# A gated cross-attention and expert layer: the prologue without its repeated products, its small transfers regrouped, and the query loop unrolled with the first thresholds inside it

### What is the reference?

```python
def sparsemax(x):                      # sum of clip(x - tau, 0) is 1
    x = x - jnp.max(x, axis=-1, keepdims=True)
    zs = -jnp.sort(-x, axis=-1)
    rho = jnp.arange(1, x.shape[-1] + 1, dtype=x.dtype)
    cssv = jnp.cumsum(zs, axis=-1) - 1.0
    k = jnp.maximum(jnp.sum(zs > cssv / rho, axis=-1, keepdims=True), 1)
    tau = jnp.take_along_axis(cssv, k - 1, axis=-1) / k.astype(x.dtype)
    return jnp.clip(x - tau, 0.0)

def attention(q, k, v):                # 16 heads of 16
    qh, kh, vh = (_split_heads(a @ W + b) for a, W, b in ((q, Wq, bq), (k, Wk, bk), (v, Wv, bv)))
    attn = sparsemax(jnp.einsum('bhqd,bhkd->bhqk', qh, kh) * 16 ** -0.5)
    out = jnp.einsum('bhqk,bhkd->bhqd', attn, vh)
    return out.reshape(B, T, 256) @ Wo + bo

x = x + tanh(g_xattn) * attention(layernorm(x), ctx, ctx)
x = x + tanh(g_ffn) * experts(layernorm(x))   # 8 experts, top 1, 256 -> 1024 (gelu) -> 256, 384 rows each
```

### What was edited?

The twelve products of the identity with the constants ahead of the first small transposes are gone. The eight small transfers that TensorE and ScalarE waited for together are two groups, five and three; `sel` is issued between them and `neg32` last. On TensorE the product with `sel` is two parts around the covariance product, and its wait for `vs` comes ahead of them. On VectorE the statistics of `x` are taken in four places, and the value parts, the `bob`, `nega` and `negb` work are spread between the first norms. The query loop is unrolled over the chunks in order 0 to 15 (before: one of each block in turn), with two banks for the queries, two for the spread products and one for the variances; the thresholds of pieces 0, 1 and 2 are inside it, those of piece 3 in the first half of the attention. The first half waits for two pieces, the second for all four. GpSimd's copies of the values begin after the first value part.

```diff
+        q_bank = (S[0][:, 2 * 512:2 * 512 + D], S[0][:, 512:512 + D])
+        spread_bank = (S[1][:, 0:512], S[1][:, 512:2 * 512])
+        var_bank = S[1][0:2 * Q, 2 * 512:3 * 512]
...
-        def halves_of_chunks(eng, half):
+        def halves_of_chunks(eng, half, between=lambda: None):
             half(0, 0, 1, None)
+            between()
             half(1, 0, 0, 0)
...
-            gp.wait_ge(s_vc, 1)
             for t in range(NT):
                 g, h0 = t // KT, FIRST_HEAD[t % KT]
+                gp.wait_ge(s_vc, g + 1)
                 wide = lambda ap: ap[:, :, t, 0:3 * HW].rearrange("p b (h e) -> p b h e", e=HW)
...
                              (rows[2:4, :], bk_d.rearrange("(g p) -> g p", p=P)),
+                             (bvr[:], one(bv_d, D)),
                              (rw[:], rw_d),
-                             (b1r[:], b1_d.rearrange("e (f p) -> (e f) p", p=P)),
-                             (bvr[:], one(bv_d, D)),
-                             (gcol[:, 0:1], one(gx_d, 1).to_broadcast([P, 1])),
+                             (b1r[:], b1_d.rearrange("e (f p) -> (e f) p", p=P))):
+                act.dma_start(dst, src).then_inc(s_small, 16)
+            act.dma_start(sel[:], sel_d).then_inc(s_sel, 16)
+            for dst, src in ((gcol[:, 0:1], one(gx_d, 1).to_broadcast([P, 1])),
                              (gcol[:, 1:2], one(gf_d, 1).to_broadcast([P, 1])),
                              (bob[:], one(bo_d, D).to_broadcast([P, D]))):
-                act.dma_start(dst, src).then_inc(s_small, 16)
-            act.dma_start(sel[:], sel_d).then_inc(s_sel, 16)
-            act.dma_start(neg32[:], neg_d).then_inc(s_neg, 16)
+                act.dma_start(dst, src).then_inc(s_gates, 16)
             for g in range(DH):
                 act.dma_start(stage[g * Q:g * Q + HH, 0:W], neg_d[g * HH:(g + 1) * HH, :]).then_inc(s_neg, 16)
+            act.dma_start(neg32[:], neg_d).then_inc(s_neg, 16)
...
-            act.wait_ge(s_small, 16 * 8)
-            nc.scalar.activation(tg[:], gcol[:], ACT.Tanh).then_inc(s_tg, 1)
             act.wait_ge(s_vp, 1)
             nc.scalar.copy(vs[:].rearrange("l b d -> l (b d)"), S[1][0:L, 0:B * D]).then_inc(s_vs, 1)
+            act.wait_ge(s_cxT, 2)
+            nc.scalar.copy(kN.rearrange("l n d -> l (n d)"), X[1][0:L, :]).then_inc(s_cxc, 1)
+            act.wait_ge(s_gates, 16 * 3)
+            nc.scalar.activation(tg[:], gcol[:], ACT.Tanh).then_inc(s_tg, 1)
             act.wait_ge(s_var, 1)
             nc.scalar.activation(sd[:], mv[:, :, 1], ACT.Sqrt, bias=eps[:, 0:1]).then_inc(s_sd, 1)
-            act.wait_ge(s_cxT, 2)
-            nc.scalar.copy(kN.rearrange("l n d -> l (n d)"), X[1][0:L, :]).then_inc(s_cxc, 1)
...
-            for j in range(4):
...
+            def deviations(j):
                 act.wait_ge(s_varT, j + 1)
                 if j >= 1:
                     act.wait_ge(s_t0, j)
-                nc.scalar.activation(sdT, X[j % 2][0:2 * Q, :], ACT.Sqrt).then_inc(s_sdT, 1)
+                nc.scalar.activation(sdT, var_bank, ACT.Sqrt).then_inc(s_sdT, 1)
+            turned_input(0)
+            turned_input(1)
+            for c in range(NCH):
+                queries(c)
+                if c + 2 < NCH:
+                    turned_input(c + 2)
+                if c >= 6 and c % 4 == 2:
+                    deviations((c - 6) // 4)
...
                     relu(j, l, 4, 1)
                 if i is not None:
                     relu(i, f, 1, 0)
+                if first and f == 0:
+                    deviations(3)
                 if j is not None:
...
-            for k in range(4):
+            def measured_input(k):
                 dve.wait_ge(s_x[k], 16)
                 for c in range(4 * k, 4 * k + 4):
                     ins = nc.vector.bn_stats(stats[:, c, :], x[:, c, :])
-            link(ins)
-            norm_scales()
+                return ins
+            measured_input(0)
...
+            measured_input(1)
...
+            measured_input(2)
+            def values(g):
                 dve.wait_ge(s_sp, g + 1)
                 for b in range(B):
                     ins = nc.vector.tensor_tensor(
                         VB[:, b, g * KT:(g + 1) * KT, :].rearrange("p t (h d) -> p t h d", d=HD),
                         S[g][:, 0:KT * D].rearrange("p (t b h d) -> p t b h d", b=B, d=HD, h=HH)[:, :, b],
                         ind32[:, g * KT:(g + 1) * KT, g * HH:(g + 1) * HH].unsqueeze(3).to_broadcast([P, KT, HH, HD]), ALU.mult)
-            ins.then_inc(s_vc, 1)
-            dve.wait_ge(s_tg, 1)
-            nc.vector.tensor_scalar(bob[:], bob[:], tg[:, 0:1], None, ALU.mult).then_inc(s_bob, 1)
-            dve.wait_ge(s_neg, 48)
-            nc.vector.tensor_copy(negb[0:2 * H, :], neg32[:])
...
+            link(measured_input(3))
+            norm_scales()
+            values(0)
             dve.wait_ge(s_sd, 1)
             link(nc.vector.reciprocal(rs[:], sd[:]))
-            with dve.Fori(0, CB) as i:
-                for s in range(B):
-                    c = i + CB * s
-                    dve.wait_ge(s_xt[s], i + 1)
...
-            for b in range(B):
-                dve.wait_ge(s_qc[b], CB + 1)
+            def normed(c):
+                i, u = divmod(c, 2)
+                dve.wait_ge(s_xt[u], i + 1)
+                nc.vector.tensor_scalar(xn[:, u, :], x[:, c, :], mv[:, c, 0:1], rs[:, c:c + 1],
+                                        ALU.subtract, ALU.mult).then_inc(s_xn[u], 1)
+            def halved(j):
+                for u in range(2):
+                    dve.wait_ge(s_qc[u], 2 * j + 3)
+                nc.vector.tensor_copy(qh[:, :, j * 512:(j + 1) * 512], qT[:, :, j * 512:(j + 1) * 512]).then_inc(s_qh, 1)
+            def products(j):
+                dve.wait_ge(s_qh, j + 1)
                 for g in range(DH):
-                    nc.vector.tensor_copy(qh[:, g, b * T:(b + 1) * T], qT[:, g, b * T:(b + 1) * T]).then_inc(s_qh, 1)
+                    dve.wait_ge(s_cq, j * DH + g + 1)
+                    nc.vector.tensor_tensor(qcq[:, g, j * 512:(j + 1) * 512], spread_bank[g],
+                                            qh[:, g, j * 512:(j + 1) * 512], ALU.mult).then_inc(s_qq, 1)
             def guess(j):
                 dve.wait_ge(s_sdT, j + 1)
@@ -788,17 +803,40 @@
                 nc.vector.tensor_scalar(slope[j // 2][:, j % 2 * 512:(j % 2 + 1) * 512], sdT, SLOPE[0], SLOPE[1],
                                         ALU.mult, ALU.add).then_inc(s_t0, 1)
...
+            normed(0)
+            normed(1)
+            values(1)
+            normed(2)
+            normed(3)
+            dve.wait_ge(s_tg, 1)
+            nc.vector.tensor_scalar(bob[:], bob[:], tg[:, 0:1], None, ALU.mult).then_inc(s_bob, 1)
+            normed(4)
+            dve.wait_ge(s_neg, 48)
+            for g in range(DH):
+                ins = nc.vector.tensor_copy(nega[g * Q:g * Q + HH, :], stage[g * Q:g * Q + HH, 0:W])
+            normed(5)
+            link(nc.vector.tensor_copy(negb[0:2 * H, :], neg32[:]))
             dve.wait_ge(s_tz, 1)
-            for j in range(4):
-                for g in range(DH):
-                    n = j * DH + g
-                    dve.wait_ge(s_cq, n + 1)
-                    dve.wait_ge(s_qh, DH * (j // 2) + g + 1)
-                    nc.vector.tensor_tensor(qcq[:, g, j * 512:(j + 1) * 512], S[n // 2 % 2][:, n % 2 * 512:n % 2 * 512 + 512],
-                                            qh[:, g, j * 512:(j + 1) * 512], ALU.mult).then_inc(s_qq, 1)
-                if j > 0:
-                    guess(j - 1)
-            guess(3)
+            normed(6)
+            halved(0)
+            normed(7)
+            products(0)
+            normed(8)
+            normed(9)
+            guess(0)
+            normed(10)
+            halved(1)
+            normed(11)
+            products(1)
+            normed(12)
+            normed(13)
+            guess(1)
+            normed(14)
+            halved(2)
+            normed(15)
+            products(2)
+            guess(2)
+            halved(3)
...
+                if first and f == 0:
+                    products(3)
                 if i is not None:
                     newton(i, f, 1)
+                if first and f == 0:
+                    guess(3)
...
-            for _ in range(12):
-                mm(S[0][:, 0:C_IND], ident, cst[:, 0:C_IND], start=True, stop=True)
-            pe.wait_ge(s_small, 16 * 8)
+            pe.wait_ge(s_small, 16 * 5)
...
+            pe.wait_ge(s_vs, 1)
+            pe.wait_ge(s_sel, 16)
+            def selected(g):
+                for t in range(KT):
+                    last = mm(S[g][:, t * D:(t + 1) * D].rearrange("p (b c) -> p b c", b=B), sel[:, t * P:(t + 1) * P],
+                              vs[:, :, g * P:(g + 1) * P], start=True, stop=True)
+                last.then_inc(s_sp, 1)
+            selected(0)
             pe.wait_ge(s_cxc, 2)
             pe.wait_ge(s_smc, 1)
```

(208 more changed lines are left out.)

### What did one profiled run look like?

One profiled execution on the slowest core, in us unless ns is written; L12 is line 12 of the kernel. 1 busy time (PEld: TensorE's weight loads), 2 busy tenths in 40 slices (PEclk: granted clock), 3 DMA queues, 4 the chain that ended last, 5 costly groups with the idle time before them and its releaser, 6 DMA issues.

```text
span 551.7 us, 11928 instructions
## 1 busy us (share of the span) xinstructions
PE 389.8 (71%) x4362; PEld 300.7 (55%) x4362; DVE 343.0 (62%) x830; ACT 215.8 (39%) x400; POOL 160.0 (29%) x192
## 2 busy tenths in 40 slices
PE   6859768888787888888645820299789679778600
PEld 3549457767666666767534720176556456556400
DVE  6753725666666777766656670167887887986222
ACT  1206425555555555556513420044334334334300
POOL 4039200000000000000007627106566464480073
PEclk9858968999999999999955555599999999999955
DMA  7970000000000000000000002405256154130045
GB/s 247 371 246 0 0 2 1 4 1 0 0 0 0 0 0 0 0 0 0 0 1 3 0 19 103 174 20 196 62 180 202 41 194 145 74 115 30 29 133 171
DMA packets 26219, 38.11 MB, mean 69 GB/s; under 512 B 1779, under 2 KB 22618, under 8 KB 25943
## 3 DMA queue, kind: packets, MB, share of 16 engines
q1 hardware_dynamic: 23792, 32.87, 17.8%
q0 software_dynamic: 1536, 4.20, 2.3%
q10 hardware_dynamic: 871, 0.78, 0.5%
HBM read 27.35 MB, written 10.49 MB: 69 GB/s over the span
## 4 chain that ended last, share of the span: by engine, by line
PE 48%; DVE 28%; issue 15%; ACT 3%; POOL 2%; DMA 2%; DVEq 1%; POOLq 0%; ACTq 0%
PE S L1081 13%; PE S L1455 7%; PE S L1443 7%; PE X L1081 6%; DVE qT L1044 4%; DVE VB L1028 4%; DVE rlo L816 4%; PE S L1150 3%; PE X L1268 3%; DVE hT L833 3%; POOL qT L545 2%; PE S L1094 2%; PE S L1404 2%; PE S L1130 2%; PE X L1397 1%
## 5 line engine op out<-in xcount | busy, mean ns | idle before, releaser
L611 ACT ACTIVATE r<-S 128x768 f16<-128x768 f32 (+1 forms) x160 | 107.3, 703 | 95.7 <-PE S L1081 95.6
L1455 PE MATMUL S<-r,qT 128*128 128x256 f16 x384 | 73.6, 273 | 27.3 <-DVE qT L1044 26.8
L678 ACT ACTIVATE qT<-S,b1e 128x384 f16<-128x384 f32 x64 | 37.2, 581 | 128.3 <-PE S L1443 128.3
L1044 DVE TENSOR_TENSOR qT<-hT,qT 128x384 f16<-128x384 f32 x64 | 53.2, 831 | 38.8 <-ACT hT L680 38.6
L1081 PE MATMUL S<-partsT,nega 128*128 128x128 bf16 x640 | 53.9, 223 | 19.1 <-DVE partsT L846 15.0
L514 POOL TENSOR_TENSOR rest<-delta 128x16 f32<-128x16 f32 x16 | 3.5, 216 | 214.7 <-DVE delta L857 214.7
L523 POOL TENSOR_TENSOR KB<-w,scale 128x512 f16<-128x512 f32 x32 | 43.7, 1395 | 74.8 <-PE S L1455 65.3
L1455 PEld LDWEIGHTS S<-r,qT 128*128 128x128 f16 x384 | 37.5, 98 | 44.7 <-DVE qT L1044 34.0
L1081 PEld LDWEIGHTS S<-partsT,nega 128*128 128x128 bf16 x640 | 39.3, 99 | 31.5 <-DVE partsT L846 17.7
L1455 PE MATMUL S<-w2l,qT 128*128 128x256 f16 x192 | 52.3, 272 | 0.0
L523 POOL TENSOR_TENSOR r<-w,scale 128x512 f16<-128x512 f32 x32 | 48.4, 1543 | 10.9 <-DMA w<-w_dram 10.9
(11 more groups left out here) (182 smaller groups left out, 724.4 us busy)
## 6 DMA issues: line engine op xcount, KB each, us to landing
w<-w_dram SPq DMA_DIRECT2D x16, 1024.0 KB, 8.5
dispatch_rows<-x SPq DMA_DIRECT2D x2, 1536.0 KB, 15.4
bufr<-dispatch_rows SPq DMA_DIRECT2D x8, 384.0 KB, 6.6
expert_rows<-eo SPq DMA_DIRECT2D x8, 384.0 KB, 3.0
x<-x_dram SPq DMA_DIRECT2D x4, 512.0 KB, 9.8
out_dram<-x SPq DMA_DIRECT2D x4, 512.0 KB, 3.4
b2b<-b_dram SPq DMA_DIRECT2D x8, 128.0 KB, 7.6
cst<-cst_dram SPq DMA_DIRECT2D x1, 352.5 KB, 3.3
```

The source lines that it names most:

```text
L611: nc.scalar.activation(rh[:, s, a * P:b * P], S[s][:, a * P:b * P], ACT.Relu).then_inc(fast.relu[s], 1)
L678: nc.scalar.activation(hh[:, f, :], bank, ACT.Gelu, bias=b1e[:, s, f:f + 1], scale=1 / WS)
L1044: nc.vector.tensor_tensor(hl[:, f, :], hT[:, f % 2, :], hh[:, f, :], ALU.subtract).then_inc(s_hl, 1)
L1455: last = mm(S[1][:, 512 * t:512 * t + D], h[:, f, t * P:(t + 1) * P], w2_part(w, s, f), start=f == 0 and n == 0, stop=f == FT - 1 and n == 2)
```

### What were the times without the change?

| what | value |
| --- | --- |
| time, median of 3 runs | 554.09 us (553.54 to 556.28) |
| the profiled execution's own time | 553.6 us |
| its span | 551.7 us |
| busy: TensorE, VectorE, ScalarE, GpSimd | 389.8, 343.0, 215.8, 160.0 us |
| TensorE busy, 20 to 25, 25 to 30, 30 to 40, 40 to 50 us | 2.90, 5.00, 4.35, 9.96 us |
| granted TensorE clock, 0 to 20, 25 to 43, 46 to 67, 70 to 76 us | 1.00, 0.50, 1.00, 0.50 to 0.51 |
| VectorE busy, 50 to 60 us | 4.08 us |
| landing of the four pieces of `x` | 7.0 to 16.6 us after issue |

### What was predicted before the run?

The prediction took one dependent chain through TensorE to set the time of the first 77 us. Savings of 2 + 5 + 2 + 2.5 = 11.5 us, minus 1, gave 10.5 us, so 543.5 us, range 536.5 to 550.5 us.

### Did it help?

The edit saved 2.6% of the run time.

The changed kernel takes 539.17 us (median of 4 executions, 535.87 to 541.25) against 553.82 us of the kernel before (4 executions, 551.86 to 556.28). The ratio is 0.9735, with a 95% interval of 0.9688 to 0.9782: 14.65 us less, a faster kernel.

The account below looks back on a forecast made before the run.

Parts of the forecast that it names:

- Removing the repeated products: Ahead of the key projection on TensorE: without them it can begin at 11.46 us; offers 5 us, 2 us kept.
- The half clock in the projection: Without the repeated products the clock may sit at 0.50 in the projections, doubling about 4 us of work.
- The start of the projection: The key projection can begin at 11.46 us, when ScalarE has copied the turned context.
- The first norm: Ahead of the query products: VectorE's new order has the norm ready when the `sel` product ends, 5 us saved.
- The sentence that the `sel` product stays 8.65 us: Before the query products on TensorE: the product with `sel` keeps its length of 8.65 us.
- The thresholds: Between last query and first scores: 10.4 us leave, 7.5 return in the loop, about 1 in the first half; net 2.
- The scores at the full clock: First scores, 5.40 us before: with TensorE busy up to them they run at full clock, 2.5 us saved.
- One microsecond lost to fetching longer code: Unrolled code: delays on fetching it while the expert weights load cost 1 us.
- The way to the slower side: Query loop: interleaved waits keep TensorE's clock at 0.50, ending near 559 us; chance 0.06 of slower by over 0.5%.

### Why was the prediction right in its range, and which steps missed?

**The main cause of the outcome** is the earlier first norm of the query loop: at 39.0 us before. The changed kernel was profiled twice: at 31.2 us in an ordinary execution of 539.35 us, and at 27.0 us in its fastest, of 535.87 us. The ordinary one sums up: 7.8 us from the first norm, 3.2 us from there to the first scores (32.1 against 28.9 us), 2.3 us in the first scores (5.40 against 3.08). That is 13.3 of the 14.2 us by which its last combining product comes earlier. About 4.4 of the 7.8 us are VectorE's: the second value part, `bob` and the negative tables no longer stand ahead of the first norm. With that order put back alone the kernel took 545.1 us instead of 539.2 to 540.0, and its first norm came 5.3 us later, 0.9 of it by a small transfer that landed later in that execution. The other 3.4 us are not taken apart by any run: the `sel` product starts at 21.6 us instead of 25.3, behind an earlier projection, and the statistics of `x` are spread. In the kernel before with the `sel` product moved ahead alone the first norm came 2.3 us earlier and the time was 550.9 us against 554.7.

**Removing the repeated products, forecast to bring 2 us.** This step failed. The kernel before without them, and with its transfers regrouped, took 552.92 us against 553.02. The prediction followed the chain through TensorE and missed what stood beside it: VectorE took all the statistics of `x`, until 19.8 us, before it read the keys, so a projection that ended 3.8 us earlier was waited for by nobody. In the changed kernel a gain from their removal is not shown either. With the twelve products put back it took 541.3 us, 1.4 to 2.2 us more, but as ratios to the kernel before that is 0.9756 against 0.9735 and 0.9760; and its first norm, at 29.9 us, came before the 31.2 us of the ordinary execution. The projection began 4.6 us later there, but took 1.95 us instead of 3.62, and a pass of the `sel` product 387 ns instead of 640: the rate gave back what the products cost. The half clock in the projection without them was foreseen and came. The start of the projection, forecast for 11.46 us behind ScalarE's copy of the turned context, came at 11.16 us, but by another wait: the copy ended at 9.85 us, and the last of the five small transfers landed at 10.34.

**The first norm, forecast 5 us earlier by the new order on VectorE.** The mechanism was right, and the order was worth 4.4 us. With the 2 us for the products the front was put at 7; it came to 7.8 us in the ordinary execution. That the two sums lie so close is luck, as the rest did not come from where it was expected. The sentence that the `sel` product stays 8.65 us missed for the fastest execution, where it took 4.8 us and the first norm came 12 us earlier. Whether TensorE reaches the full clock in the projections differs between executions of one kernel, and the forecast had not allowed for it.

**The thresholds, forecast 10.4 us out, 7.5 back in the loop, 1 in the first half: net 2.** The loop with its three pieces takes 27.1 us in the fastest execution against 20.0, close to the forecast, and norm to scores fell by 3.2 us in the ordinary one. But most of that needs no interleaving. With all four pieces behind the loop it was 29.8 us from the norm to the scores, against 28.9 in the ordinary execution and 32.1 before, so interleaving brings at most 0.9 us, and the last combining product came 0.6 us later. Of the other 2.3 us, 0.9 lie in the loop (19.1 against 20.0) and 1.4 behind it (9.0 against 10.4), where the first half now waits for two pieces instead of four: the last threshold was written 1.8 us after the scores had begun. The wait and the unrolled loop were not changed back one at a time, so this division is read from one trace.

**The scores at the full clock, forecast 2.5 us.** It came, 2.3 us, but the reason given, work on TensorE up to the scores, is not needed: with the thresholds behind the loop, where TensorE was idle in several gaps of 0.7 to 1.3 us before the scores, they took 3.1 us as well.

**One microsecond lost to fetching longer code.** Nothing in the traces shows it: the unrolled loop with the thresholds behind it took 19.1 us against 20.0 before, and with three pieces inside 27.1 us where the forecast's own terms, 20.0 and 7.5, give 27.5. The total, 10.5 us forecast and 14.65 measured, was too small mainly by this term, by the thresholds (3.2 instead of 2) and by the front (7.8 instead of 7).

**The way to the slower side**, the clock at 0.50 through the loop, did not come: the loop's products fell from 2.05 to 0.89 us a chunk within 6 us of the loop's start in the fastest execution, and after the first chunk in the ordinary one. The 559 us given for that way also does not follow from its terms: 554.1 less 7 and 2, plus 13, 3 and 1, is about 562.

What stays open: why one execution reaches the full clock at 16 us and another only past 30, with the same program; and how much of the earlier `sel` product is due to its new place, the regrouped transfers and ScalarE's new order. Three products in the idle time gave a median of 536.0 us, but the only profile of it shows the low rate.

### What carries over to other kernels?

A chain that goes through one engine is only as short as the engine beside it lets it be: before taking work out of it, look when its result is next read. Here taking 10.6 us of products out of the chain was worth nothing by itself, and moving 4.3 us of other preparation behind the first norm on VectorE was the largest part that a run shows. Compare an experiment's trace with more than one profile of its partner: the first profile of the changed kernel made another run's number nearly fit the wrong theory. Where a stage waits for all pieces of an input, let it wait for those it reads: by the trace with the thresholds behind the loop that let the scores begin 1.8 us sooner, and the elaborate interleaving added at most 0.9 us.

### What did the runs show of the hardware?

The clock that the profile states and the durations can differ. In the second profile of the changed kernel these stretches give a granted clock of 1.00, while the `sel` product in them takes 640 ns a pass, what it took before at 0.50 (the clock is the third column from the end).

```profile
20.00:25.00 5.00, 5.00 (x15) 3.83 (x14) 2.25 (x6) 2.55 (x4) 0.00 (x0) 1.00 1.00 420
25.00:30.00 5.00, 5.00 (x16) 3.86 (x15) 3.63 (x22) 0.31 (x1) 0.00 (x0) 1.00 1.05 382
```

The duration decides. The Trainium skill, "TensorE: Matmul & The Clock Gate", Part 1, "Seeing it yourself", warns that the clock's events on this chip have been "observed to be unreliable"; these rows agree.

The kernel before shows the rise itself, on its weight loads (timeline), though its granted clock is given as 1.00 throughout:

```profile
10.32 0.34 PEld L1094 LDWEIGHTS S<-cst 128*128 128x128 f32 x1 [0.32 <-issue]
10.97 4.85 PEld L1094 LDWEIGHTS S<-cst 128*128 128x128 f32 x15 [0.32 <-issue]
```

A load each 0.65 us up to 10.97, then 15 in 4.85 us, one each 0.32. So the products did raise the clock, and half of their time was spent in doing so. The same page of the Trainium skill, "What's actually happening", says that "the default state is throttled, and activity releases the throttle"; the rows agree. But being busy did not bring the full rate in every execution: in the second profile of the changed kernel TensorE was busy without a break from 11.09 to 30.7 us and its products took the half-rate times all through (423 ns a pass of the key projection against 279 before, 640 ns a pass of `sel` against 387), while in the first profile the products with `bvr` took 0.65 us for a pair from 16.41 on, against 1.13 in the second.
